# First tile's hidden values through DRAM, and delta * u of the first chunk in a place of its own, in a selective-scan and ternary-FFN kernel

### Which function is being tuned?

```python
def layer(x):                                   # one sequence, x [2048, 1024]
    z = layernorm(x)
    delta = softplus(z @ Wd.T + bd)             # [2048, 1024]
    a_pos = softplus(a_log) + 1e-4              # [1024, 16]
    # for each channel and each of 16 states, along the 2048 steps:
    #   state = exp(-delta * a_pos) * state + delta * b_param * z ;  y = sum of the 16 states
    x = x + layernorm(y @ Wo.T + bo)
    # FFN, weights rounded to -1, 0, 1 times mean(|w|), activations to 8 bits by row
    z = layernorm(x)
    h = silu(bitlinear(z, w_gate)) * bitlinear(z, w_up)    # [2048, 4096]
    return x + layernorm(bitlinear(h, w_down))
```

### What was edited?

Two things are done, and the fixed orders of all five engines are written anew for them.

- delta * u of chunk 0 is written to s_q1T (which the FFN uses later) and not over u, each block right after that block of delta. The first turn of q1 into s_q1T waits for the last s_dun of chunk 0.
- After quantizing, the hidden values of tile 0 are stored to DRAM (haside, 1 MB) and read back later into the half of s_h that tile 2 had. The FFN order becomes: gate and up of 0, 1, 2, down 1, gate and up 3, down 2, down 3, gate and up 4, down 0, and then as before.

```diff
 ORDER_PE = (
-    "a4b3ab5a2s3psasb2s2bsb2sb3s2ps21cscs5dcsg2sg3sgpgcdgsg2sg2sg8sg4dg3sg3sagadgsg4sasas3bsbg2bsbg2bsbg2"
-    "bsgbg2sg3sg5sg4sg10sg2sg2sg3sg3sg6sg2sg2cgsg3cg3sg5dgsg3sg5dgsg4sg5cg3sg3sg6sg2sg3acsgdg3sg2sg10sg2s"
...
+    "a4b4sb2sbsbsas3asapsabsb2s2bsb2sb2s2ps16cscs7dcs2g4sgpdgcsg6sg5sg8dagsg3sg8sgdgsg4sg3sg4ag2sasasbsbg"
+    "bgsbg2bsgbgbsbg3sg3sg4sg4sg11sg2sg2sg3csg4sg5sgdcgsg3sg5sg4sg3dgcg5sg3sg6sg2sdgcasg6sg4sg8sgsg3sg3sg"
...
+ASIDE = (0,)
+FFN = [("g", 0), ("g", 1), ("g", 2), ("d", 1), ("g", 3), ("d", 2), ("d", 3), ("g", 4), ("d", 0)]
+FFN += [e for tc in range(5, NC) for e in (("g", tc), ("d", tc - 1))] + [("d", NC - 1)]
+DORD = [tc for kind, tc in FFN if kind == "d"]
+DPOS = [DORD.index(tc) for tc in range(NC)]
+PAIR = [0, 1, 0, 1] + [(tc + 1) % 2 for tc in range(4, NC)]
+BACK = {0: 0}
+GONE = {2: 0}
+FREED = {0: 2}
+AFTER = {3: 1, 4: 3, 5: 0, **{tc: tc - 2 for tc in range(6, NC)}}
+
...
+        def du(q, dc):
+            if q == 0:
+                return s_q1T[:].rearrange("p a k q -> p (a k q)")[:, dc * 512:dc * 512 + LEN[0]]
+            return s_uT[:, BUF[q], dc, OFF[q]:OFF[q] + LEN[q]]
         def gid(tc, grp):
-            return (2 * tc + grp) % NH
+            return 2 * PAIR[tc] + grp
+        def did(tc, grp):
+            return 2 * (BACK[tc] if tc in ASIDE else PAIR[tc]) + grp
...
+            def stores_h():
+                for tc in ASIDE:
+                    h.wait_ge(v_q2, 2 * tc + 2)
+                    h.dma_start(out=d_h[tc], in_=s_h[:, gid(tc, 0):gid(tc, 0) + 2, :].rearrange("p a b -> p (a b)").bitcast(I16)
+                                ).then_inc(d_hs[tc], 16)
+                    yield
+            def loads_h():
+                for tc in ASIDE:
+                    h.wait_ge(d_hs[tc], 16)
+                    h.wait_ge(t_td, 8 * (DPOS[FREED[tc]] + 1))
+                    h.dma_start(out=s_h[:, did(tc, 0):did(tc, 0) + 2, :].rearrange("p a b -> p (a b)").bitcast(I16), in_=d_h[tc]
+                                ).then_inc(d_hr[tc], 16)
+                    yield
...
             def down(tc):
+                at = DPOS[tc]
                 for c in range(4):
-                    if c == 0:
+                    if c == 0 and tc in ASIDE:
+                        h.wait_ge(d_hr[tc], 16)
+                    elif c == 0:
                         h.wait_ge(v_q2, 2 * tc + 2)
...
             def ffn():
-                for tc in range(NC):
-                    yield from gate_up(tc, 0)
-                    yield from gate_up(tc, 1)
-                    if tc > 0:
-                        yield from down(tc - 1)
-                yield from down(NC - 1)
+                for kind, tc in FFN:
+                    if kind == "g":
+                        yield from gate_up(tc, 0)
+                        yield from gate_up(tc, 1)
+                    else:
+                        yield from down(tc)
...
                     h.wait_ge(t_q1T, tc + 1)
+                    if tc == 0:
+                        h.wait_ge(g_dun, 128)
...
-                            if j == 0 and 2 * tc + grp >= NH:
-                                h.wait_ge(t_td, 8 * ((2 * tc + grp - NH) // 2 + 1))
+                            if j == 0 and tc in AFTER:
+                                h.wait_ge(t_td, 8 * (DPOS[AFTER[tc]] + 1))
+                            elif j == 0 and tc in GONE:
+                                h.wait_ge(d_hs[GONE[tc]], 16)
...
-                        h.tensor_tensor(s_dl[:, BUF[q], ec, OFF[q]:OFF[q] + LEN[q]], s_t0[:, i % 2, 0:LEN[q]],
-                                        s_t0[:, i % 2, 512:512 + LEN[q]], ALU.add).then_inc(g_dl, 1)
-                        yield
-                    for dc in range(KC):
+                        d = s_dl[:, BUF[q], ec, OFF[q]:OFF[q] + LEN[q]]
+                        h.tensor_tensor(d, s_t0[:, i % 2, 0:LEN[q]], s_t0[:, i % 2, 512:512 + LEN[q]],
+                                        ALU.add).then_inc(g_dl, 1)
+                        yield
+                        if q == 0:
+                            h.wait_ge(g_dl, ec + 1)
+                            h.wait_ge(a_lnT, CHUNK[0])
+                            h.tensor_tensor(du(q, ec), s_uT[:, 0, ec, 0:LEN[0]], d, ALU.mult).then_inc(g_du, 1)
+                            yield
+                    for dc in range(KC if q > 0 else 0):
                         if dc == 0:
                             h.wait_ge(t_b, 8 * q + 8)
                         h.wait_ge(g_dl, 8 * q + 8)
-                        u = s_uT[:, BUF[q], dc, OFF[q]:OFF[q] + LEN[q]]
-                        h.tensor_tensor(u, u, s_dl[:, BUF[q], dc, OFF[q]:OFF[q] + LEN[q]], ALU.mult).then_inc(g_du, 1)
+                        h.tensor_tensor(du(q, dc), du(q, dc), s_dl[:, BUF[q], dc, OFF[q]:OFF[q] + LEN[q]],
+                                        ALU.mult).then_inc(g_du, 1)
                         yield
...
-                    h.tensor_scalar(s_dun[:, DUN_AT[k]:DUN_AT[k] + LEN[q]], s_uT[:, BUF[q], dc, OFF[q]:OFF[q] + LEN[q]],
+                    h.tensor_scalar(s_dun[:, DUN_AT[k]:DUN_AT[k] + LEN[q]], du(q, dc),
```

More of the change, by code:

```diff
@@ L43 @@
 ORDER_SP = (
-    "x2p5xpxp4xp2xp6xp14xp100op4xpop4xopqpqpqpqpqpqpqpqpqpqpqpqxpqpqpqpqopqpqpqxpqxpqpqpqpqxpqpqpq2xq4xr2"
-    "2or2xr4oxr4or2xr2ox2r8x3r11or2xr3oxoxr6or2xr12or3xr4or4xr13or4or20"
+    "x2p5xpxp15xp3xp6xp2xp99op4xpop4xpopqpqpqpqpqpqpqxpqpqpqpqmpqopqpqpqpqx2pqpqpqpqpqpqpqpqxpqpqpqxq5xr1"
+    "9nr5or3xroxr5or2xrox2r8x3r8oxr2or3xr3oxr3or5xr16oxror3xr12or4or24"
 )
 ORDER_PE = (
-    "a4b3ab5a2s3psasb2s2bsb2sb3s2ps21cscs5dcsg2sg3sgpgcdgsg2sg2sg8sg4dg3sg3sagadgsg4sasas3bsbg2bsbg2bsbg2"
@@ L49 @@
-    "bsgbg2sg3sg5sg4sg10sg2sg2sg3sg3sg6sg2sg2cgsg3cg3sg5dgsg3sg5dgsg4sg5cg3sg3sg6sg2sg3acsgdg3sg2sg10sg2s"
-    "gsg2sg2asg3sbabgagsb2g2dgsgsg2sb2gsgbgsb3g3sg3bsbgbgsbgbgsbg2sg3sgsg5sg3sgsg5cg3sg2sg2sg3dscgsg2sg3s"
-    "g3dcgsg2sg6sgcg4sg2sg3sg2sg2sg4sdg3sg5sg7sgsg2sgsg2sg2sg2sg3dgsg3sgsg5cg3sg2sg2sg2sgsg4sg4dgsg2sg2sg"
-    "5cg2sg3sg2sg2sgsg4sg4sdg3sg2sg5sg6sgsg2sgsg3sgsg4sg3sg2sg5sgcg9dcg13dg55"
+    "a4b4sb2sbsbsas3asapsabsb2s2bsb2sb2s2ps16cscs7dcs2g4sgpdgcsg6sg5sg8dagsg3sg8sgdgsg4sg3sg4ag2sasasbsbg"
@@ L53 @@
+    "bgsbg2bsgbgbsbg3sg3sg4sg4sg11sg2sg2sg3csg4sg5sgdcgsg3sg5sg4sg3dgcg5sg3sg6sg2sdgcasg6sg4sg8sgsg3sg3sg"
+    "3sagbab2dsab2gsbg3sg2sb2gsgbgbgsg4b2sgbg2sb2g2sbg3sg3sg4scgsg2sg3sg3cdcgsg4sg3sg2dgsg2sg3sg4sg3sg4sg"
+    "2cg2dgsg2sg2sg2sgsg3sg5sg3sgsg4sg7sgsg2sgsg2sg2sg2sgdgsgsg3sgsg5sg7sgsg2sgsgcsg2sgsg4sg3sg2dgcsgsg8s"
+    "g2sg2dgsg3sgsg4sg3sgsg5sg7sgsg2sgsg2sg2sg4sg3sgsg2cg4cg6dg9dg63"
 )
 ORDER_ACT = (
-    "a2p5apap2b2s2pb2p3b2p2ab2p4as2asps2psps2ps2psps4ps2pyps2as2ps2psps2bsps2psps2bysbs2bsbs2bsbs2bs8ysps"
@@ L56 @@
[L56 to L60, removed]
@@ L61 @@
-    "gs5t2cts2tys9fs2ds3cs2ys5gs2ds3cs5gs2ys2t3cs2ts11fs2ys6gs5ds2ygs6t4s12ys5fs8gs2ys2ds7gs5t2cts2tys15f"
-    "sys3gs4ds7gs2ys2t2cts2ts13ys3fs4gs4ds4ys3gs4t4s9ys8fs8gs2ys8gs3tyt2ctfdcg2dt4fg2t4ft4f"
+    "a2p5apap2b2s2psbs2psbs2psbs2bs2psps2pspsypsps2psbs2psps2pbs2psaspsaps2ysasps2psasps2bs2psps2psbs2psy"
+    "sbs2p2sbsbs2bsbs2bs5ys6pspsps2psps2psps2psysps2psps2psp2spspsps2psp2sps2yps2p2sps2pspsp2s2psps2psps2"
+    "psysps2psps2psps2psp2sp2spspspspypspspspscspsp2scspsp2spspsp2spspspsypspspspsp2spspspspspspspsp2s2ps"
@@ new lines @@
+    "p2sps2ypds2psps2pcs5gs2dsp2s2yp3scp2s2gs2pspsp3sgs2p3daps3psgs2ypspsgs2dps5pspsps2gs2ypspsp2aptstsps"
+    "tps2psasps2tsas4bs2ybs2bs2bs2bs2bs2bs2bs2fsys4gs7gs3t4s2ys9fststscs2t2s2ys4fds2cs6gs3ys3gs2dstctstst"
+    "s7fs3ysgs2ds2csas5gs3yst4s12fs5ygs2ab2s2bs2ads2abs2bsbs4ysgs2bs2bs4bs2bt4s3bs2ybs2bs2bs2bs2bs2fs6gs2"
+    "ys4cs8gs2ytcds2cs2t2sts9ds2fs2ys5gs10gs2ys3t2cts2tds8ys8fs4gs5ys7gs5t4s4ys13fs2ys6gs2ds9ys6gs4tst3s5"
+    "ys11fs6cs2ys4gs7ygs2ds4cs4t4s6ys3ds2fs8gs4ys7gs4tst3s5ys11fs4ys4gs9gyct2ct2dfgdgt4fg2t4ft4f"
@@ L63 @@
 )
 ORDER_DVE = (
[L65 to L69, removed]
@@ L70 @@
-    "4g3s2g2s9g3s2g3s2rs17fs8g3s2g2s8g2sgs2g3rcdefcdg3eg8rfg11rf2"
+    "a2pa2pa2sps5ps10ps5ps4as2ps3as2psps3p2s4ps6ps5pspsp2spspspsp2spspsp2spspspsp2spspsps2ps2ps18ps5ps5ps"
+    "35cs3cs19ps3dps3es2ps3ds2cpsps2es2gpsgs2dgsg2s2cs2g2sgsg3s3aeg5s2ds3esg2rgsg3s3rg2s4gs2g2s3as2ag2sgs"
+    "g3s3as2rs32fg2sgsg2s5g3sg3srs12fs3cs4ds2es2fs2cs4dsg2sgsg2s5eg3sg3s3cs3rds3es6fag2s4csgsg2s4dg2sgsg3"
+    "s14fs3as2ag2egs2as2rs5g2s7gs5gsgs2g3s2rs15fs6g2sgs2g2s3cs6ds2g2eg4s2cs2rcs5ds4es5fs2ds4esg2sgs2g2s7g"
@@ L71 @@
+    "2sgs2g3s2cs2rs4ds12fs2es2g2s2gs2g2s8g2sgs2g3s2rs17fs8g2s7gs2g2s8g2sgs2g3s2rs16fs6cs6dg2sgs2g2s2es2g2"
+    "s6cgs2g3s2ds2rs2es7fs8g2sgs2g2s8g2sgs2g3s2rs16fs8g2sgs2g2s6g2cg4dcredefg11rfg11rf2"
 )
 ORDER_POOL = (
-    "a4babab4ab3s4bs2bsvsbs2bsvbs2bs2vsbsas3vs3vs4vs3bs2vs3vbs2bs2vbsbs2bsvbswsb2sbsvbsb2sb2s3vps3vpsps2p"
-    "s2vsps2vps2ps3vps2ps2vps2psvspsps2vps2ps2vps2ps2vps3ps2vsps2vsps2ps2vps3vps3ps2vsps2ps2ps2vsps2pspsp"
-    "svpspspspspvspspspvspv2sp2spspspspspspspspspspsvpspspspsvpspspspspvspspcs2dvs2v2cs4vbsds3vs4vscp5sps"
@@ L76 @@
[L76 to L80, removed]
```

(70 more changed lines are left out.)

### Where does the old version spend its time?

One profiled execution on the slowest core, in us unless ns is written; L12 is line 12 of the kernel. 1 busy time (PEld: TensorE's weight loads), 2 busy tenths in 40 slices (PEclk: granted clock), 3 DMA queues, 4 the chain that ended last, 5 costly groups with the idle time before them and its releaser, 6 DMA issues.

```text
span 1349.8 us, 21119 instructions; the slowest of 8 cores (1340.0 to 1349.8 us)
## 1 busy us (share of the span) xinstructions
PE 1022.3 (76%) x5094; PEld 472.0 (35%) x5094; DVE 1007.6 (75%) x1253; ACT 904.7 (67%) x1368; POOL 797.2 (59%) x1242
## 2 busy tenths in 40 slices
PE   0445333351877489999998869999999999999995
PEld 0212100010333234444443435444444444444442
DVE  2359998866979968889899986778887887864230
ACT  2698699998788887665566777755567566742211
POOL 2475788999879868437475657575643644523001
PEclk9957755565889689999999998999999999999998
DMA  8989955789778856405257303461531522414434
GB/s 179 288 264 286 310 131 170 207 270 276 260 218 278 204 160 124 127 14 188 66 141 200 80 1 126 79 188 65 155 126 17 172 92 81 142 34 139 131 96 133
DMA packets 64571, 209.79 MB, mean 155 GB/s; under 512 B 7105, under 2 KB 11585, under 8 KB 64450
## 3 DMA queue, kind: packets, MB, share of 16 engines
q1 hardware_dynamic: 55906, 187.47, 43.5%
q0 software_dynamic: 8544, 20.97, 9.9%
HBM read 200.03 MB, written 20.97 MB: 164 GB/s over the span
## 4 chain that ended last, share of the span: by engine, by line
DVE 24%; PE 22%; issue 18%; ACT 13%; POOL 11%; DMA 9%; DVEq 1%; POOLq 0%; ACTq 0%; SPq 0%
DVE s_s L773 15%; PE p_gu L505 13%; POOL s_dun L944 5%; PE p_dn L540 5%; ACT p_ab L619 5%; DMA s_w<-wdT 3%; POOL stg L984 2%; DVE s_qs L855 2%; DMA s_td<-tdq 2%; PE p_b L436 2%; ACT stg L655 2%; ACT s_sg L680 1%; DVE s_h L851 1%; DVE s_bn L734 1%; PE p_y L449 1%
## 5 line engine op out<-in xcount | busy, mean ns | idle before, releaser
L944 POOL TENSOR_SCALAR s_dun<-s_uT,s_bprm 128x512 f32<-128x512 bf16 (+1 forms) x640 | 391.4, 630 | 282.2 <-DVE s_s L773 280.8
L773 DVE TENSOR_TENSOR_SCAN s_s<-p_ab,s_state,s_dun 128x512 bf16<-128x512 f32 (+1 forms) x512 | 491.4, 1002 | 67.5 <-ACT p_ab L619 34.1
L619 ACT ACTIVATE p_ab<-s_dl,s_nega 128x512 f32<-128x512 bf16 (+1 forms) x640 | 378.5, 600 | 241.6 <-DVE s_s L773 239.6
L449 PE MATMUL p_y<-s_s,s_ident 128*128 128x512 bf16 (+1 forms) x640 | 169.4, 395 | 176.6 <-DVE s_s L773 175.9
L505 PE MATMUL p_gu<-s_tu,s_q1T 128*128 128x512 fp8e4 x1024 | 235.2, 382 | 16.9 <-ACT s_sg L680 10.9
L540 PE MATMUL p_dn<-s_td,s_h 128*128 128x512 fp8e4 x1024 | 232.5, 381 | 10.2 <-ACT s_t L638 5.9
L505 PE MATMUL p_gu<-s_tg,s_q1T 128*128 128x512 fp8e4 x1024 | 233.5, 381 | 7.9 <-ACT s_q1T L646 7.9
L773 DVE TENSOR_TENSOR_SCAN s_s<-p_ab,s_dun 128x512 bf16<-128x512 f32 x128 | 150.1, 1211 | 25.1 <-ACT p_ab L619 11.9
L449 PEld LDWEIGHTS p_y<-s_s,s_ident 128*128 128x128 bf16 x640 | 60.8, 104 | 277.5 <-issue 249.0
L505 PEld LDWEIGHTS p_gu<-s_tu,s_q1T 128*128 128x128 bf16 x1024 | 98.9, 98 | 139.4 <-issue 28.8
L505 PEld LDWEIGHTS p_gu<-s_tg,s_q1T 128*128 128x128 bf16 x1024 | 100.1, 98 | 124.4 <-issue 11.8
(11 more groups left out here) (85 smaller groups left out, 1071.8 us busy)
## 6 DMA issues: line engine op xcount, KB each, us to landing
s_td<-tdq SPq DMA_DIRECT2D x128, 512.0 KB, 4.7
stg<-wgs SPq DMA_DIRECT2D x64, 512.0 KB, 5.7
stg<-wdns SPq DMA_DIRECT2D x64, 512.0 KB, 6.2
s_x<-x SPq DMA_DIRECT2D x32, 512.0 KB, 5.1
stg<-wus SPq DMA_DIRECT2D x26, 512.0 KB, 6.3
out<-s_x SPq DMA_DIRECT2D x16, 512.0 KB, 5.7
out<-s_f POOLq DMA_DIRECT2D x16, 512.0 KB, 5.6
s_w<-wdT POOLq DMA_DIRECT2D x3, 2048.0 KB, 21.4
```

Source lines behind the costliest of these rows:

```text
L449: i = h.matmul(p_y[:, 0:ln], s_ident[:], s_s[:, (4 * u + n) % 12, 0:ln], start=(u % 4 == 0 and n == 0), stop=(u % 4 == 3 and n == 3))
L619: h.activation(out=p_ab[:, k % 2, 0:LEN[q]], in_=s_dl[:, BUF[q], dc, OFF[q]:OFF[q] + LEN[q]], func=AF.Exp, scale=s_nega[:, k % 128:k % 128 ...
L773: h.tensor_tensor_scan(s_s[:, k % 12, 0:LEN[q]], p_ab[:, k % 2, 0:LEN[q]], s_dun[:, DUN_AT[k]:DUN_AT[k] + LEN[q]], s_state[:, k % 128:k % ...
L944: h.tensor_scalar(s_dun[:, DUN_AT[k]:DUN_AT[k] + LEN[q]], s_uT[:, BUF[q], dc, OFF[q]:OFF[q] + LEN[q]], s_bprm[:, k % 128:k % 128 + 1], 1.0 ...
```

### What were the times without the change?

| what | value |
|---|---|
| median of 3 runs | 1355.9 us (1355.81 to 1356.9) |
| the profiled execution's own time | 1351.36 us |
| its span, slowest core | 1349.8 us (the 8 cores: 1340.0 to 1349.8) |
| TensorE matmul busy (PE) | 1022.3 us, 76% |
| VectorE busy (DVE) | 1007.6 us, 75% |
| ScalarE busy (ACT) | 904.7 us, 67% |
| GpSimd busy (POOL) | 797.2 us, 59% |

### What was expected?

Up to about 340 us weight passes, first-chunk scans and DMA share the core; from about 500 us TensorE sets the pace. 29 - 13 + 10 = 26 us less, 2 given back: 1332 us, range 1318 to 1349.

### Did it help?

The kernel now needs 1.1% less time.

The changed kernel takes 1341.1 us (median of 4 runs, 1338.8 to 1343.3) against 1355.9 us in the same comparison: the ratio is 0.9892, with a 95% interval of 0.9872 to 0.9912. It is 14.7 us faster, where 1332 us was forecast. In some executions part of the cores run at a lower granted clock and take longer; these are left out of every time and ratio here, and a ratio with its interval is worked out from the single executions, so it can differ a little from the quotient of two medians. The span of the profiled execution, median of the eight cores, goes from 1345.3 to 1328.4 us (slowest core 1349.8 to 1337.3 us).

The account below looks back on a forecast made before the run.

Parts of the forecast that it names:

- first part: Before the FFN: delta * u written block by block to its own place; first scan some 26 us earlier, 10 us counted.
- The moved work: Gate and up of tile 2, 16 steps, go before the first down projection into idle TensorE time: 29 us gained.
- The delay from VectorE's work for tile 2: Before the third chunk's delta: VectorE work brought forward where VectorE is already 51.3 us busy of 60; 13 us lost.
- The head: Stretch before the FFN: first scan near 56 us instead of 82.63 us, of which 10 us count as gain.
- new waits: Waits brought by the change, place not named: 2 us of the gain given back.

### Why was the forecast right in its main step and too large in its gain?

**The main cause.** The kernel is faster because gate and up of tile 2, 128 matmuls and 27.5 us of TensorE, are done before the first down projection, where TensorE had idle time, instead of behind it, where TensorE is busy 92% of the time. Averaged over the cores, TensorE is busy 28.5 us less between the first down matmul and the end (795.2 to 766.7 us); between the first gate and the first down matmul it is busy 23.8 us more, but that stretch grew by 8.9 us only, because its idle time fell from 38.4 to 23.5 us. With tile 0 kept in DRAM alone and the old first part, the kernel took 1343.7 us against 1351.8 us (ratio 0.9941, about 8 us less), with 27.0 us less TensorE work behind the first down; the whole change took 1341.1 against 1355.9 us (ratio 0.9892, 14.7 us less). The place of its own for delta * u, added to it, is thus worth about 0.5%, 6.6 us.

**The moved work: right.** The forecast took 29 us off the part that TensorE bounds, as 16 steps at the measured price of a matmul. Measured: 28.5 us less busy time there, and the late stretch stayed as full as before, 96.00 of 100 us.

**The delay from VectorE's work for tile 2: near in size, its cause not tested.** The forecast allowed 13 us for it. From the first gate matmul to the first down matmul the kernel before took 133.0 us, the changed one 141.9 us and the one with tile 0 aside alone 142.9 us (means of the cores): 9 to 10 us more. It fits VectorE that its busy time in that stretch rose from 119.7 to 127.4 us and its idle time stayed small, 13.3 and 14.5 us, although four scans fewer fall into it (57 instead of 61). No run took VectorE's part of tile 2 away. ScalarE pays as well; the timeline of the changed kernel, core 4, shows one group of four silus:

```profile
389.31 1.28 ACT L730 ACT_TABLE_LOAD   x1
390.61 2.42 ACT L730 ACTIVATE s_sg<-p_gu,s_r1g 128x512 bf16<-128x512 f32 x4
393.05 1.28 ACT L667 ACT_TABLE_LOAD   x1
394.34 1.30 ACT L667 ACTIVATE p_ab<-s_dl,s_nega 128x512 f32<-128x512 bf16 x2
```

Two table loads of 1.28 us go with each group while scans run between, so the two groups of tile 2 bring 5.1 us of loads beside their 4.8 us of silu into this stretch (over the whole kernel core 4 has 56 loads instead of 58). The Trainium skill, in "ScalarE: Activation LUTs", section "What ACT_TABLE_LOAD costs", gives a load about 1283 ns and, beside it, a drain of about 1380 ns. The trace agrees on the load; the next ACTIVATE starts 1.30 us after the load began, so the drain is not seen here.

**The head: the step that failed.** The forecast let the first part bring the FFN 10 us forward, from a first scan 26 us earlier. The first scan did come 25.8 us earlier, but the first gate matmul came 9.9 us later, at 358.4 instead of 348.5 us. The step took it for granted that the FFN starts earlier when the scans do, and did not count the scans that the new order puts ahead of it. Two things are behind it.

First, the lead of the scans melts, because the engines that feed them were not free. Windows of the 25.8 us by which the first scan moved, core 4, busy us of TensorE, weight loads, VectorE, ScalarE and GpSimd, before:

```profile
57.50:83.30 25.80, 13.62 (x50) 5.08 (x48) 6.10 (x9) 23.95 (x44) 14.71 (x19) 0.70 0.85 230
```

and after:

```profile
57.50:83.30 25.80, 14.26 (x47) 5.11 (x48) 20.96 (x19) 25.43 (x45) 23.52 (x32) 0.80 0.44 129
```

VectorE filled up from 6.10 to 20.96 us, but ScalarE was already 23.95 us busy and only exchanged work: its 16 exponentials for the scans took the place of 3 of 9 weight slices, of the softplus of 2 of 6 blocks of delta and of 2 pieces of s_uT, and the DMA share fell from 0.85 to 0.44, as fewer slices were taken. At 83 us the changed kernel was 15 scans ahead, at 200 us 12, at 262 us 8, and behind in weight slices (6 scaled instead of 10 at 200 us). The 128th scan came 10.9 us earlier.

Second, the new order places 12 more scans ahead of the first gate matmul, 169 instead of 157. TensorE sums the scans in fours, and the gate stands in its order right behind such a sum: behind the 39th before (scans 153 to 156), behind the 42nd now (scans 165 to 168); one more scan had started by then in each. TensorE on core 4, before:

```profile
348.69 1.03 PE L449 MATMUL p_y<-s_s,s_ident 128*128 128x512 bf16 x4
349.56 3.62 PE L505 MATMUL p_gu<-s_tg,s_q1T 128*128 128x512 fp8e4 x16
```

and after, where the sum waits 2.85 us for its scan and the gate matmul follows it without a pause:

```profile
359.82 1.77 PE L494 MATMUL p_y<-s_s,s_ident 128*128 128x512 bf16 x4 [2.85 <-DVE s_s L823]
361.38 8.05 PE L550 MATMUL p_gu<-s_tg,s_q1T 128*128 128x512 fp8e4 x32
```

Averaged over the cores, scan 156, the last that the old order needed, ended at 346.3 us before and at 329.6 us in the changed kernel, 16.6 us earlier; but the gate there needs scan 168, which ended at 357.1 us. The 12 scans took 27.5 us, more than the lead. They are not the whole of it: the gate's own input (s_q1T of tile 0) was written at 349.8 us, 7 us later than before, so without the extra sums it could have started some 8 us earlier than it did, but still no earlier than before. No run had the new order with the old number of scans there.

With tile 0 aside alone and that order the first gate matmul came at 365.7 us, 17.2 us later than before; the new first part took 7.3 us off that. So the first part was worth 7.3 us where 10 were forecast, and what the forecast did not have at all is the 17.2 us. That the larger number of scans is needed there, because tile 2's work then keeps VectorE from them, is likely but was not tried.

**The sum.** Forecast: 29 for the moved work, 13 lost to the delay, 10 won at the head, 2 lost to new waits, 24 us in all. Measured, averaged over the cores: 28.5 us won by the moved work, 8.9 lost between the first gate and the first down, 10.3 lost at the head, and 6.8 us won by less idle time on TensorE behind the first down, 16.2 us in all; the timed runs give 14.7 us. The head came out 20 us worse than forecast, the waits 9 us and the delay 4 us better. The last two made good more than half of the first, and that was luck: nothing in the forecast's reasoning ties them together. The smaller idle time comes with the new order of tiles: it is there with tile 0 aside alone (7.0 us) and not with the place of its own alone (0.1 us); what it is made of was not looked into.

**What bounds the part before the FFN.** The forecast named no one engine for it, and the runs found none. In the changed kernel, 21.6 us less work on ScalarE brought the first gate matmul 5.7 us forward, 26.8 us less on GpSimd 1.9 us, 19.3 us less on VectorE 4.7 us, and 19 MB less through DMA nothing. The reading that is left is that, with the orders fixed, each engine's next piece waits for a piece of another, and a relief of one is handed on only in part; it was not shown by relieving two at once.

**The place of its own, by itself.** With nothing aside and the old order from 262 us on, the kernel took 1354.2 us against 1351.8 us (ratio 1.0012, 0.9999 to 1.0026): the first scan came at 57 us, and the 128th ended at 284.2 us, later than the 282.3 us of before. In the joined order one scan waited 16.4 us for GpSimd, which was scaling weights. In the new order for tile 2 the same early scans brought about 7 us, so whether they pay depends on what stands behind them in the order. How much of the 16.4 us is due to joining two orders stays open.

### What carries over to other kernels?

Work of the engine that bounds the second half is worth nearly its full time when it is moved into idle time of the first half, but then look at what must happen before the first piece of the second half can start, and count how much later that comes: here it took back 19 of 35 us. An earlier start of a chain is worth only what the engines that feed it have free in the gained time; VectorE's empty row is not enough when ScalarE's row is full. Where every engine runs a fixed order, count in the new order how many pieces stand ahead of the milestone: here there were 12 more scans.

### What did the runs show that was not expected?

Taking 19 MB of weight loads out of a stretch in which DMA is 79% busy did not move the stretch at all: the share fell to 64% and the first gate matmul stayed at 358.5 us. A high DMA share was no sign that DMA set the pace here. And the store and the load of tile 0's hidden values cost nothing that can be seen: the issues took 0.3 us each and the transfers, 1 MB each, landed in 5.6 us, the store issued at 406 us and the load at 582 us, 62 us before the first transpose that reads it (core 4).
